# Attention unit order, output projection order and row tile order in a GRU, attention and mixture-of-experts kernel

## The edit

Four things differ. TensorE issues both pairs of scores of a unit before the turn of the unit two back, instead of one pair on either side of it. ScalarE copies the turned map of unit u-2 after the exponentials of unit u, instead of that of unit u-1, and copies a finished row tile after that. The output projection runs over the output chunks on the outside and the input chunks on the inside, and signals each output chunk as its four products end. The row tiles are taken in the order 1, 2, 3, 0, and counters and the bank of a tile go by a tile's place in that order.

```diff
-        UNITS = [(i, c) for i in range(QT) for c in range(4)]
+        TILES = (1, 2, 3, 0)
+        UNITS = [(i, c) for i in TILES for c in range(4)]
...
-        OT_AT = (0, 1, 2, 3)
-        WO = [(k, c) for k in OT_AT for c in range(KD)]
...
-            def squares(eng, unit, b, i):
+            def squares(eng, unit, b, n):
+                i = TILES[n]
                 tile = osT[:, :, i * P:(i + 1) * P]
-                eng.wait_ge(O_ok, b * QT + i + 1)
+                eng.wait_ge(O_ok, b * QT + n + 1)
...
-                    if c == 1 and i:
-                        squares(pool, g, b, i - 1).then_inc(sq_p, 1)
+                    if c == 1 and u >= 4:
+                        squares(pool, g, b, u // 4 - 1).then_inc(sq_p, 1)
...
-                    if c == 0 and i >= 2:
-                        pe.wait_ge(O_ok, b * QT + i - 1)
+                    if c == 0 and u >= 8:
+                        pe.wait_ge(O_ok, b * QT + u // 4 - 1)
...
                 for u in range(NU + 3):
                     if u < NU:
                         scores(u, 0)
+                        scores(u, 1)
                     if 2 <= u < NU + 2:
                         turn(u - 2)
-                    if u < NU:
-                        scores(u, 1)
                     if u >= 3:
                         weigh(u - 3)
...
-                for k, c in WO:
-                    if c == 0:
-                        pe.wait_ge(oT_d, b * KD + OT_AT.index(k) + 1)
-                    last = mmul(K[4 + c][:], wT[:, k, 5 * D + c * P:5 * D + (c + 1) * P], oT[:, k, :], start=k == OT_AT[0], stop=k == OT_AT[-1])
-                    if k == OT_AT[-1]:
-                        last.then_inc(x2_pe, 1)
+                for c in range(KD):
+                    for k in range(KD):
+                        if c == 0:
+                            pe.wait_ge(oT_d, b * KD + k + 1)
+                        last = mmul(K[4 + c][:], wT[:, k, 5 * D + c * P:5 * D + (c + 1) * P], oT[:, k, :], start=k == 0, stop=k == KD - 1)
+                    last.then_inc(x2_pe, 1)
...
-                def heads(i):
-                    act.wait_ge(PV_ok, b * NU + (i + 1) * 4)
-                    cp(osT[:, :, i * P:(i + 1) * P], like(K[6 + i % 2][:], osT[:, :, i * P:(i + 1) * P])).then_inc(O_ok, 1)
+                def heads(n):
+                    i = TILES[n]
+                    act.wait_ge(PV_ok, b * NU + (n + 1) * 4)
+                    cp(osT[:, :, i * P:(i + 1) * P], like(K[6 + n % 2][:], osT[:, :, i * P:(i + 1) * P])).then_inc(O_ok, 1)
 
                 for u in range(NU + 3):
                     if u < NU:
                         exps(u)
+                    if 2 <= u < NU + 2:
+                        pT(u - 2)
                     if u >= 3 and UNITS[u - 3][1] == 3:
-                        heads(UNITS[u - 3][0])
-                    if 1 <= u <= NU:
-                        pT(u - 1)
+                        heads((u - 3) // 4)
```

More of the change, by code:

```diff
@@ L699, in weigh @@
                     pe.wait_ge(TD_ok, b * NU + u + 1)
-                    if c == 0 and i >= 2:
-                        pe.wait_ge(O_ok, b * QT + i - 1)
+                    if c == 0 and u >= 8:
+                        pe.wait_ge(O_ok, b * QT + u // 4 - 1)
                     for kb in range(i + 1):
                         for hf in range(2):
-                            last = mmul(K[6 + i % 2][64 * hf:64 * hf + 64, c * P:(c + 1) * P], vv[:, kb, c * P + hf * DH:c * P + (hf + 1) * DH],
+                            last = mmul(K[6 + u // 4 % 2][64 * hf:64 * hf + 64, c * P:(c + 1) * P], vv[:, kb, c * P + hf * DH:c * P + (hf + 1) * DH],
                                         DT[:, u % 2, hf, kb * P:(kb + 1) * P], start=kb == 0, stop=kb == i, tile_position=(0, 64 * hf))
@@ L1187, in _ @@
                 pT(NU - 1)
-                last_tile = slice((QT - 1) * P, QT * P)
+                last_tile = slice(TILES[-1] * P, (TILES[-1] + 1) * P)
                 dve.wait_ge(O_ok, b * QT + QT)
@@ L1198, in _ @@
                 v.tensor_tensor(rsq[:], rsq[:], nwt[:], ALU.mult).then_inc(rn_ok, 1)
-                for n, c in enumerate(OT_AT):
+                for c in range(KD):
                     dve.wait_ge(rb_pe, b + 1)
```

## What the kernel has to compute

```python
q, k = (prep(q), prep(k))            # 16 half-heads of width 32
scores = einsum('bhqd,bhkd->bhqk', q, k) / sqrt(dh)
attn = softmax(scores + causal)
attn = attn[:, :nh] - attn[:, nh:] * lmbda
out = einsum('bhqk,bhkd->bhqd', attn, v)
o = out * rsqrt(mean(out * out over groups of 8) + EPS) * (1.0 - L_INIT)
x = x + einsum('bsd,od->bso', o, wo)
y = causal_conv(x, cond)             # 4 taps, per channel
x = x + moe(y)
```

## The kernel as it stood

| what | value |
|---|---|
| time, median of 3 runs | 3126.15 us (3125.58 to 3127.65) |
| profiled execution, its own time | 3122.21 us |
| its span in the profile | 3120.5 us |
| granted TensorE clock, mean | 0.958 |
| PE busy | 2813.8 us (90%) |
| DVE busy | 1688.9 us (54%) |
| ACT busy | 1099.1 us (35%) |
| POOL busy | 629.2 us (20%) |

### Profiler output for the unedited kernel

One profiled execution on the slowest core, in us unless ns is written; L12 is line 12 of the kernel. 1 busy time (PEld: TensorE's weight loads), 2 busy tenths in 40 slices (PEclk: granted clock), 3 DMA queues, 4 the chain that ended last, 5 costly groups with the idle time before them and its releaser, 6 DMA issues.

```text
span 3120.5 us, 141184 instructions
## 1 busy us (share of the span) xinstructions
PE 2813.8 (90%) x61760; PEld 2094.3 (67%) x61760; DVE 1688.9 (54%) x7242; ACT 1099.1 (35%) x4948; POOL 629.2 (20%) x2387
## 2 busy tenths in 40 slices
PE   8999999999999999999999998998978977599990
PEld 6888888888888888888887644444434443477770
DVE  4666666666666666666666525245253263622226
ACT  3433443444344334444343324133151251144330
POOL 2222222222222222222222100000000010156550
PEclk9999999999999999999999999989999998799995
DMA  3111111111111111111110000000000000388878
GB/s 132 45 34 45 44 36 40 39 43 32 41 42 35 39 39 43 32 41 41 37 34 29 28 1 1 34 1 1 34 1 21 14 1 7 125 314 316 296 257 319
DMA packets 75035, 211.85 MB, mean 68 GB/s; under 512 B 9522, under 2 KB 27986, under 8 KB 71890
## 3 DMA queue, kind: packets, MB, share of 16 engines
q1 hardware_dynamic: 58706, 157.05, 15.0%
q0 software_dynamic: 13440, 41.98, 3.9%
q10 hardware_dynamic: 2304, 4.20, 0.4%
HBM read 146.56 MB, written 56.62 MB: 65 GB/s over the span
## 4 chain that ended last, share of the span: by engine, by line
PE 45%; DVE 29%; ACT 11%; issue 7%; POOL 4%; DMA 4%; POOLq 0%; DVEq 0%; SPq 0%; ACTq 0%
PE banks L562 16%; PE banks L649 8%; DVE arena L1059 5%; ACT arena L868 3%; POOL arena L463 3%; ACT arena L875 3%; DVE arena L1067 3%; DVE arena L1081 3%; PE banks L680 3%; DVE arena L1063 3%; PE banks L821 3%; DVE arena L1070 2%; DVE arena L1074 2%; DVE arena L1068 2%; DMA y_d<-arena 2%
## 5 line engine op out<-in xcount | busy, mean ns | idle before, releaser
L562 PE MATMUL banks<-arena 128*4 128x128 f32 x49152 | 1533.3, 273 | 43.3 <-DVE arena L1072 6.3
L562 PEld LDWEIGHTS banks<-arena 128*4 128x4 f32 x49152 | 1223.6, 87 | 324.4 <-DVE arena L1081 184.8
L1059 DVE STREAM_TRANSPOSE arena<-banks 128x128 f32<-128x128 f32 x512 | 163.5, 319 | 383.1 <-PE banks L562 383.1
L868 ACT ACTIVATE arena<-arena 128x16 f32<-128x16 f32 x512 | 116.3, 227 | 707.5 <-DVE arena L1063 707.5
L568 PE MATMUL banks<-arena 128*32 128x128 f32 (+2 forms) x7208 | 331.9, 296 | 12.2 <-DMA arena<-wih_dram 7.9
L851 ACT ACTIVATE arena<-banks 128x512 f32<-128x512 f32 (+5 forms) x465 | 199.0, 434 | 352.7 <-PE banks L693 101.4
L649 PE MATMUL banks<-arena 128*128 128x512 f32 x640 | 279.0, 593 | 1.4 <-POOL arena L465 1.4
L461 POOL TENSOR_TENSOR arena<-arena 128x8 f32<-128x8 f32 x512 | 108.2, 211 | 629.4 <-ACT arena L868 626.6
L649 PEld LDWEIGHTS banks<-arena 128*128 128x128 f32 x640 | 120.8, 190 | 151.9 <-issue 151.9
L568 PEld LDWEIGHTS banks<-arena 128*32 128x32 f32 x7208 | 210.7, 111 | 14.2 <-issue 12.5
L465 POOL COPY arena<-arena 128x16 f32<-128x16 f32 x512 | 109.7, 214 | 393.6 <-DVE arena L1081 393.6
(11 more groups left out here) (200 smaller groups left out, 3413.8 us busy)
## 6 DMA issues: line engine op xcount, KB each, us to landing
arena<-comb_d SPq DMA_DIRECT2D x96, 640.0 KB, 6.6
arena<-y_d SPq DMA_DIRECT2D x16, 1024.0 KB, 7.6
arena<-experts_dram SPq DMA_DIRECT2D x64, 240.0 KB, 3.4
comb_d<-arena SPq DMA_DIRECT2D x64, 192.0 KB, 2.1
arena<-experts_dram SPq DMA_DIRECT2D x32, 320.0 KB, 3.8
comb_d<-arena SPq DMA_DIRECT2D x32, 256.0 KB, 2.4
arena<-attn_w_dram SPq DMA_DIRECT2D x24, 256.0 KB, 2.7
arena<-x_blocks_dram SPq DMA_DIRECT2D x16, 256.0 KB, 3.9
```

What stands on the lines that cost most here:

```text
L562: last = mmul(group(n, j), h[:, u % 2, k // 2, :, 1].rearrange("p (b q) -> p b q", q=2)[:, :, k % 2], grouped(whh[:, k, n * D:(n + 1) * D] ...
L868: av(sig1[:, :, 2], pre1, ACT.Sigmoid).then_inc(A_in, 1)
L1059: v.transpose(turned1[:].rearrange("p f b q -> p f q b"), in_chunks(K[0])).then_inc(turned_1, 1)
```

## Expected

The prediction took attention's loop to be bound by a ring of waits, with no engine full. Its terms, 45 us loop, 8 us drain and 20 us output projection, sum to 73 us: 3053 us from 3126.15, range 3028 to 3083.

## Timing with the edit

New time over old: 0.9669, so faster.

| | before | after |
|---|---|---|
| time, median | 3126.9 us (3125.58 to 3131.68) | 3024.43 us (3018.78 to 3029.18) |
| ratio | | 0.9669, 95% interval 0.9647 to 0.9691 |
| profiled execution, span | 3120.5 us | 3027.4 us |
| granted TensorE clock, mean | 0.958 | 0.969 |

What follows compares the result with a forecast made beforehand.

Steps and rivals of the forecast that it cites:

- the loop's term: Attention loop over 64 units: 45 us gained of TensorE's 67.4 us wait before the turns; wide-unit period from 6.19 to 5.1 us.
- the ring: Attention loop: TensorE's turn waits for VectorE's copy, second scores follow the turn, VectorE's second maximum waits; period 6.19 us.
- the floor of a wide unit: 512-wide unit in attention: VectorE's own work from second maximum to next first maximum, 4.73 us without a pause.
- The drain, put at 8 us: End of attention: finishing with narrow tile 0 instead of the 512-wide one saves 2 us a batch, 8 us.
- The output projection, put at 20 us: Output projection: first chunk after 4 products; three batches gain 14.0 us less some 2, the last 7.7; 20 us.
- The other side: Attention loop: late turn and copies close the ring over the weighting, 6.7 us per 512-wide unit, 3136 us; slower 0.03.

## Afterwards

### Why the direction was right and the predicted gain too small

**The main cause.** Two loop orders held attention in a ring of waits, and opening it is worth 65 of the 103 us. Before, TensorE made the turn (the transposes) of unit u-2 between the two pairs of scores of unit u. The turn waited for VectorE's last copy, the second scores waited behind the turn, and VectorE waited for them: 1.47 us of the 6.19 us of one 512-wide unit, and 28.0 us ahead of all such maxima. With both loop orders changed and nothing else, the kernel took 3063.39 us against 3129.74, and the period of such a unit was 4.64 us, which is VectorE's own work. With ScalarE's order changed alone it took 3126.31 against 3128.33, no difference. With TensorE's alone it took 3107.15 against 3129.74, and the same unit took 5.59 us, as ScalarE's copy, still tied to the newest turn, then held the exponentials. TensorE's order opens the first ring, ScalarE's removes the one behind it.

**The step that failed: the loop's term, put at 45 us, measured 65 us, because it counted TensorE's waiting only.** The prediction named the ring correctly and the floor of a wide unit (VectorE's 4.73 us without a pause). It then took 5.1 us for the period, because two nearly full engines would hold each other up, and two thirds of TensorE's 67.4 us of waiting in front of the turns as gained. The period came down to 4.64 us, so in the wide units they do not hold each other up. The wait in front of the turns fell by 55.3 us, to 12.1, while TensorE waited some 9 us more elsewhere; with the loop orders alone its idle time in attention fell by 46.0 us. So the 45 us were near, partly by luck. What the term put at nothing is TensorE's busy time. For the same instructions it fell by 19.1 us with the loop orders alone, and by 15.9 us with the ring open and the projection changed as well. In the profile of before, 92 us of the attention stages passed at a granted clock of 0.50, the lower level; with the loop orders alone it was 58 us.

**The drain, put at 8 us, came out near that by luck.** The drain is the stage from the last scores to the squares of the last tile. The estimate was 2 us a batch for ending with the narrow tile. With the ring open it in fact shrank by 27 us over four batches, from 52.7 to 25.6. The loop took 13.6 us of it back, as the wide tile's turns and weightings moved under the narrow tile's scores, and the stage ahead of the projection 6.0 us. What was left is 7.5 us in the stages and 6.6 us by the ratios (3033.58 us with the old tile order against 3128.33, ratio 0.9690, and 0.9669 with the new one). The intervals of these two ratios overlap, and the attention stages differ by as much between two profiles of the same order, so 7 us is the best figure and not a sure one. With the ring closed the row order is worth nothing: alone it took 3128.18 against 3129.74.

**The output projection, put at 20 us, brought 20.9 us where it was expected and 7 us more behind.** The first output chunk was complete after 4 products instead of 13, VectorE's convolution started 7.7 us earlier and still took a chunk every 3.49 us, and TensorE's wait ahead of the router fell from 4.67 to 0.78 us in three batches (for ScalarE, which copies a projection out of its bank) and from 11.5 to 3.8 us in the last. What the sum lacked is the clock: the old wait of 4.67 us was followed by a stretch at a granted clock of 0.50. Without the wait the clock stayed at 1.00, and the stage from router to next attention was 7 us shorter over three batches, with the same 0.9 us of idle time in each. With the projection's order alone the kernel took 3103.95 us against 3129.74, ratio 0.9909, 28 us. The Trainium skill, in "TensorE: Matmul & The Clock Gate", section "Part 1: The HAM clock gate", holds that throttled is the default state and that activity releases the throttle, with 1.2 and 2.4 GHz as the two levels. The trace agrees: 0.50 behind the wait of 4.67 us, 1.00 in the same place behind one of 0.78 us.

**The other side.** The case named for a slower kernel was a ring that closes over the late turn, its copies and the weighting instead, with 6.7 us for a wide unit. A second ring exists: with TensorE's order changed alone ScalarE waited 2.10 us for the late turn, copied, and only then took the next exponentials. It runs over the exponentials and not over the weighting, and it was shorter than the old ring (5.59 us against 6.20 in the same unit). In the full change ScalarE's later copy takes it away.

The parts add up: 65 us for the loop orders, 28 us for the projection and 7 us for the row order make 100 us of the 103 us measured. What stays open is the share of the clock inside the attention stages. These took 336.3 us in the profile of the kernel with only the projection changed and 328.2 us in that of the kernel before, with the same order of instructions in them, and TensorE's busy time differed by 18 us between the two. So of the 19.1 us above, the direction is borne out by every profile with TensorE's new order, and the amount is not.

### What to carry to other kernels

When every engine idles a little in a loop, look for an instruction that waits for a copy and stands, in program order, ahead of work that is already free to run. Here, moving the free work ahead of it brought the period of the widest unit down to the busiest engine's own work, with nothing to discount; the narrow units kept some waiting. Check each engine's order for the same pattern, since opening one ring shows the next: one of two such edits gave nothing, the other a third, and both together everything. Ask of a removed TensorE wait what its clock loses behind it (here 4.67 us of wait cost another 2.3 us), and take a shortened drain at what the loop in front and the stage behind do not take back.

### What the runs showed of the hardware

TensorE's waits can cost more than their length. Behind the wait of 4.67 us ahead of the router products the clock was at 0.50 for 3 to 6 us of the stage, and with a wait of 0.78 us in its place for none of it. What the lower level costs is seen in the turns. Eight took 1.06 us at a granted clock of 1.00, and 1.94 us in the drain of before at 0.50:

```profile
1918.70 1.94 PE L693 MATMUL banks<-arena 128*128 128x128 f32 x8 [2.83 <-DVE arena L1162]
```

The wait of 2.83 us in this row is not shown to be the reason: the turn before it, at 1910.87, had already taken 1.85 us for its eight.

Less waiting was not always followed by a higher clock. With the narrow tile last, TensorE was busy for 2.12 of 3.50 us near the end of the drain, then the clock fell, and the work ahead of the projection began at half clock. Stretches of after: the end of the drain, the start of the stage behind it, and that whole stage; then the end of the drain and the same stage of before.

```profile
1906.50:1910.00 3.50, 2.12 (x20) 1.17 (x18) 2.64 (x11) 2.30 (x11) 1.43 (x3) 0.97 0.00 0
1910.00:1913.10 3.10, 2.47 (x11) 1.41 (x12) 0.77 (x4) 0.88 (x2) 0.00 (x0) 0.50 0.00 0
1913.10:1916.00 2.90, 2.90 (x5) 1.03 (x4) 0.69 (x1) 0.00 (x0) 0.00 (x0) 0.50 0.03 6
...
1913.10:1933.20 20.10, 18.61 (x72) 8.43 (x70) 4.71 (x8) 4.05 (x6) 0.00 (x0) 0.91 0.01 1
```

```profile
1920.00:1924.00 4.00, 3.64 (x25) 2.94 (x24) 2.02 (x3) 0.60 (x1) 0.00 (x0) 0.50 0.00 0
1924.00:1927.50 3.50, 3.50 (x38) 2.67 (x38) 0.74 (x2) 1.19 (x2) 0.00 (x0) 0.91 0.00 0
...
1927.50:1945.50 18.00, 16.47 (x72) 7.68 (x70) 4.72 (x8) 4.06 (x6) 0.00 (x0) 1.00 0.01 1
```

The drain of before had its stretch at 0.50 too, but it was over before the next stage began. In after the same 72 matmul records take 18.61 us instead of 16.47. Over the four batches that makes the 6.0 us which the row order gives back (20.1 against 18.0 us in two of them, 18.0 in the third, 11.6 against 9.9 us in the last). The kernel with the row order changed alone shows it as well, with 8.1 us.
